# K of all tiles before V, later residual adds, and moved reciprocals, normalising items and weight gathers in a two-layer block of linear attention, causal attention and experts

## What was changed

- First stage: K of all 16 tiles, then V. K features of all tiles are kept (`kfeat`), K and V each alternate between two pairs of PSUM banks, and ScalarE instead of VectorE evacuates the transposes.
- Loads: Wv after the fifth tile's scale instead of the first, Wq and one latent weight later, Wo as soon as K is done, and the third cast behind it. The store of the pad rows moves up.
- Reciprocals of a group's denominators are computed in the last pair, ahead of that pair's copies; the "fin" items come later; LAST does all "y" items first and alternates two buffers for the transposed inputs.
- GpSimd: the last four residual adds come after three token gathers; the second half of W2 is gathered ahead of the scatter.

```diff
+    kexp = [scrF, PTb.bitcast(F32)]
+    kfeat = N2.rearrange("p (t n) -> p t n", n=1024)
...
         for t in range(NT):
-            pe.wait_ge(sm["v_tr"], TR_A + t + 1)
+            pe.wait_ge(sm["a_tr"], t + 1)
             if t == 0:
                 pe.wait_ge(sm["dWk"], 16)
-            else:
-                pe.wait_ge(sm["v_kf"], t)
+            elif t >= 2:
+                pe.wait_ge(sm["v_kf"], t - 1)
...
             ins.then_inc(sm["t_k"], 1)
-            if t == 0:
-                pe.wait_ge(sm["dWv"], 16)
-            else:
-                pe.wait_ge(sm["a_v"], t)
-            for half in range(2):
...
             if t + 2 < NT:
                 pe.wait_ge(sm["v_norm"], t + 3)
                 transpose_tile(TR_A + t + 2, aslot[t % 2])
+        pe.wait_ge(sm["dWv"], 16)
+        for t in range(NT):
+            if t < 2:
+                pe.wait_ge(sm["v_kf"], NT - 1 + t)
+            else:
+                pe.wait_ge(sm["a_v"], t - 1)
...
             if t > 0:
                 kv_tile(t - 1)
...
-            _w = [(_g - 1, "fin", j) for j in ([0, 1] if _p == 0 else range(2, 8) if _p == 1 else [])]
+            _w = [(_g - 1, "fin", j) for j in (range(2, 8) if _p == 1 else [])]
+            if _p == 0:
+                for _i in range(2):
+                    PLAN[_g, 0, 4 * _g + 2 + _i] = [(_g - 1, "fin", _i)]
...
-        ((0, 3), "rank", 0), ((0, 4), "fin", 0), ((0, 5), "fin", 1), ((0, 6), "fin", 2), ((0, 7), "fin", 3),
-        ((0, 8), "fin", 4), ((0, 9), "fin", 5), ((0, 10), "fin", 6), ((0, 11), "fin", 7),
+        ((0, 3), "rank", 0), ((0, 9), "fin", 0), ((0, 10), "fin", 1), ((0, 11), "fin", 2), ((0, 12), "fin", 3),
+        ((0, 13), "fin", 4), ((0, 14), "fin", 5), ((1, 3), "fin", 6), ((1, 4), "fin", 7),
...
-    LAST = [(3, "fin", j) for j in range(8)] + [(3, "y", x) for x in range(6)] \
-        + [(3, "zt", 0), (3, "lg", 0), (3, "y", 6), (3, "y", 7)] + [(3, k, x) for x in range(1, 4) for k in ("zt", "lg")] \
+    LAST = [(3, "fin", j) for j in range(8)] + [(3, "y", x) for x in range(8)] + [(3, "zt", 0)] \
+        + [it for x in range(1, 4) for it in ((3, "zt", x), (3, "lg", x - 1))] + [(3, "lg", 3)] \
         + [(3, "rank", 0), (3, "tb", 0), (3, "tb", 1)]
...
+            if p == 7:
+                v.wait_ge(sm["v_on"], pi)
+                v.tensor_add(out=oD[64:128, :], in0=o[64:128, 0:512], in1=oD[64:128, :])
+                v.tensor_add(out=oD[0:64, :], in0=o[0:64, 512:1024], in1=oD[0:64, :]).then_inc(sm["v_od"], 1)
+                group_reciprocals(g)
             v.tensor_copy(out=OF[0:64, p, :], in_=o[0:64, 0:512])
-            v.tensor_copy(out=OF[64:128, p, :], in_=o[64:128, 512:1024])
+            copied = v.tensor_copy(out=OF[64:128, p, :], in_=o[64:128, 512:1024])
...
+        def evacuate_inputs(t):
+            a.wait_ge(sm["t_tr"], TR_A + t + 1)
+            a.activation(out=N1v[:, 0:8, t * 128:(t + 1) * 128], in_=PSTr, func=AF.Copy).then_inc(sm["a_tr"], 1)
...
         rstd1(0)
-        g.dma_start(out=N3r[:, 8:16, :], in_=wd["aWv"].rearrange("(k p) n -> p k n", p=128)).then_inc(sm["dWv"], 16)
...
         rstd1(4)
-        g.dma_start(out=Wdkv, in_=wd["fWdkv"].rearrange("(k p) n -> p k n", p=128)).then_inc(sm["dWdkv"], 16)
+        g.dma_start(out=N3r[:, 8:16, :], in_=wd["aWv"].rearrange("(k p) n -> p k n", p=128)).then_inc(sm["dWv"], 16)
         for t in range(5, NT):
             rstd1(t)
-            if t in (6, 9, 12):
-                cast_weights((6, 9, 12).index(t))
+            if t == 8:
+                g.dma_start(out=A4r, in_=wd["aWq"].rearrange("(k p) n -> p k n", p=128)).then_inc(sm["dWq"], 16)
+            elif t == 10:
+                g.wait_ge(sm["dPad"], 32)
+                g.dma_start(out=Wdkv, in_=wd["fWdkv"].rearrange("(k p) n -> p k n", p=128)).then_inc(sm["dWdkv"], 16)
+            elif t in (12, 15):
+                cast_weights((12, 15).index(t))
+        g.wait_ge(sm["t_k"], NT)
+        g.dma_start(out=N3r[:, 0:8, :], in_=wd["aWo"].rearrange("(k p) n -> p k n", p=128)).then_inc(sm["dWo"], 16)
...
+        selector(selQ, "g_sel")
+        cast_weights(2)
         g.wait_ge(sm["t_kvacc"], NT)
-        selector(selQ, "g_sel")
...
         for qt in range(12, NT):
             input_scale(qt)
-        for qt in range(12, NT):
-            residual(qt)
...
         for i in range(3):
             tokens(i)
+        for qt in range(12, NT):
+            residual(qt)
...
+            if i + 2 < NB:
+                weights2(i + 2, 1)
             g.wait_ge(sm["v_ysc"], 2 * (i + 1))
...
-            if i + 2 < NB:
-                weights2(i + 2, 1)
```

More of the change, by code:

```diff
@@ L38 @@
     "v_cst", "v_pad", "v_bn", "v_st", "v_norm", "v_tr", "v_kf", "v_bd0", "v_kvb", "v_qb", "v_qf", "v_rc", "v_r", "v_qs", "v_res",
-    "v_pj", "v_on", "v_orc", "v_or", "v_ti", "v_ln2", "v_y", "v_z", "v_logit", "v_rt", "v_oh", "v_gd", "v_pos", "v_bld", "v_sel", "v_meta", "v_tab",
+    "v_pj", "v_on", "v_od", "v_orc", "v_or", "v_ti", "v_ln2", "v_y", "v_z", "v_logit", "v_rt", "v_oh", "v_gd", "v_pos", "v_bld", "v_sel", "v_meta", "v_tab",
     "v_ev", "v_ysc", "v_qp", "v_sg",
-    "a_r", "a_kexp", "a_v", "a_qexp", "a_den", "a_norm", "a_pj", "a_exp", "a_ss", "a_row", "a_z", "a_gx", "a_silu",
+    "a_tr", "a_r", "a_kexp", "a_v", "a_qexp", "a_den", "a_norm", "a_pj", "a_exp", "a_ss", "a_row", "a_z", "a_gx", "a_silu",
     "g_idn", "g_ep", "g_rstd", "g_sel", "g_lc", "g_ln2", "g_ws", "g_vone", "g_mask", "g_sel2", "g_ini", "g_rc", "g_zc", "g_zr", "g_res", "g_nb",
@@ L138, in build @@
     aslot = [stg[:, 0:1024], stg[:, 1024:2048]]
-    kslot = [stg[:, 2048:3072], stg[:, 3072:4096]]
+    kexp = [scrF, PTb.bitcast(F32)]
+    kfeat = N2.rearrange("p (t n) -> p t n", n=1024)
     vslot = [PTb[:, 0:1024], PTb[:, 1024:2048]]
@@ L189, in build @@
     ZB = zb + [selA, stg[:, 0:1024]]
+    ZTL = [ZT, stg[:, 1024:2048]]
     W1R = [accB[:, 0:16384], N1]
@@ L197, in build @@
     ysc = [N3[:, 4096:6144].bitcast(F32), N3[:, 6144:8192].bitcast(F32)]
-    padrow = N2[:, 0:2048]
+    padrow = WSb[:, 0:2048]
     def acc(t):
@@ L280, in transpose_tile @@
             if n > 0:
-                pe.wait_ge(sm["v_tr"], n)
+                pe.wait_ge(sm["a_tr"], min(n, NT))
+            if n > NT:
+                pe.wait_ge(sm["v_tr"], n - NT)
             for c in range(8):
@@ L292, in kv_tile @@
                 pe.matmul(out=PO0[:, j * 128:(j + 1) * 128], lhsT=vslot[t % 2][:, j * 128:(j + 1) * 128],
-                          rhs=kslot[t % 2][:, j * 128:(j + 1) * 128],
+                          rhs=kfeat[:, t, j * 128:(j + 1) * 128],
                           start=(t == 0 and j % 4 == 0), stop=(t == NT - 1 and j % 4 == 3))
             for j in range(8):
-                ins = pe.matmul(out=PS7[:, j:j + 1], lhsT=kslot[t % 2][:, j * 128:(j + 1) * 128],
+                ins = pe.matmul(out=PS7[:, j:j + 1], lhsT=kfeat[:, t, j * 128:(j + 1) * 128],
                                 rhs=cOnes[:, 0:1], start=(t == 0 and j == 0), stop=(t == NT - 1 and j == 7))
@@ L304, in tensor_program @@
         for t in range(NT):
-            pe.wait_ge(sm["v_tr"], TR_A + t + 1)
+            pe.wait_ge(sm["a_tr"], t + 1)
             if t == 0:
                 pe.wait_ge(sm["dWk"], 16)
-            else:
-                pe.wait_ge(sm["v_kf"], t)
+            elif t >= 2:
+                pe.wait_ge(sm["v_kf"], t - 1)
             for half in range(2):
                 for k in range(KD):
-                    ins = pe.matmul(out=QB[half], lhsT=N1v[:, k, t * 128:(t + 1) * 128],
+                    ins = pe.matmul(out=QB[t % 2 * 2 + half], lhsT=N1v[:, k, t * 128:(t + 1) * 128],
                                     rhs=N3r[:, k, half * 512:(half + 1) * 512], start=(k == 0), stop=(k == KD - 1))
             ins.then_inc(sm["t_k"], 1)
-            if t == 0:
-                pe.wait_ge(sm["dWv"], 16)
-            else:
-                pe.wait_ge(sm["a_v"], t)
-            for half in range(2):
[L320 to L323, removed]
             if t + 2 < NT:
@@ L326, in tensor_program @@
                 transpose_tile(TR_A + t + 2, aslot[t % 2])
+        pe.wait_ge(sm["dWv"], 16)
[4 more added lines that the diff above has]
+                pe.wait_ge(sm["a_v"], t - 1)
+            for half in range(2):
+                for k in range(KD):
+                    ins = pe.matmul(out=QB[t % 2 * 2 + half], lhsT=N1v[:, k, t * 128:(t + 1) * 128],
+                                    rhs=N3r[:, 8 + k, half * 512:(half + 1) * 512], start=(k == 0), stop=(k == KD - 1))
+            ins.then_inc(sm["t_v"], 1)
             if t > 0:
@@ L355, in tensor_program @@
             if i < 4:
-                pe.wait_ge(sm["v_kf"] if i < 2 else sm["a_v"], NT)
+                pe.wait_ge(sm["a_v"], NT - 1 if i < 2 else NT)
             else:
@@ L423, in tensor_program @@
                 pe.wait_ge(sm["g_ws"], 1)
-                pe.wait_ge(sm["v_tr"], TR_B + 4)
+                pe.wait_ge(sm["v_tr"], 4)
             elif i == 4:
@@ L429, in tensor_program @@
```

(59 more changed lines are left out.)

1 line of the change is left out of this document (removed), and 2 rows, old and new, of the table _each.

## The program it belongs to

```python
# x: (8, 2048, 1024) float32; one sequence per core
def _L0_attn_ref(x, Wq, Wk, Wv, Wo):          # 16 heads of 64
    Qf, Kf = phi(x @ Wq), phi(x @ Wk)         # phi = elu + 1
    Kv = einsum('bhlm,bhln->bhmn', Kf, V);  K1 = Kf.sum(over tokens)
    out = (Qf @ Kv) / (Qf @ K1 + 1e-6)
    return out @ Wo
def _L0_ffn_ref(x, ...):
    x = x + _mla(_rmsnorm(x, g1), ...)        # causal softmax attention, K and V from a latent of 512
    x = x + _moe(_rmsnorm(x, g2), ...)        # 8 experts of 2048, top 2, softmax gates
    return x
x = x + _L0_attn_ref(_layernorm(x), ...)
x = x + _L0_ffn_ref(_layernorm(x), ...)       # the residual is added outside too
```

## Where the time went without the edit

| | |
|---|---|
| time, median of 3 | 1616.82 us (1614.4 to 1803.33) |
| profiled execution, its own time | 1618.47 us |
| its span, slowest core | 1616.9 us (cores 1583.9 to 1616.9) |
| TensorE busy | 1394.2 us (86%) |
| VectorE, ScalarE, GpSimd busy | 37%, 34%, 26% |
| granted TensorE clock, mean of the slowest core | 0.958 |
| share of the last chain: TensorE / VectorE / DMA | 75% / 10% / 6% |

### Profiler output for the unedited kernel

One profiled execution on the slowest core, in us unless ns is written; L12 is line 12 of the kernel. 1 busy time (PEld: TensorE's weight loads), 2 busy tenths in 40 slices (PEclk: granted clock), 3 DMA queues, 4 the chain that ended last, 5 costly groups with the idle time before them and its releaser, 6 DMA issues.

```text
span 1616.9 us, 29608 instructions; the slowest of 8 cores (1583.9 to 1616.9 us)
## 1 busy us (share of the span) xinstructions
PE 1394.2 (86%) x11030; PEld 798.0 (49%) x11030; DVE 597.7 (37%) x1022; ACT 543.1 (34%) x710; POOL 427.8 (26%) x466
## 2 busy tenths in 40 slices
PE   1999968999996887996888664999999899989997
PEld 0555423444443343443343223767767576657665
DVE  2553556861245668546445364111111111111111
ACT  0334523221235556676668620111111111111111
POOL 2223000365101021020020031444444344434441
PEclk9999979999998999999999875999999999999999
DMA  9999998999999999979972355323836932973774
GB/s 192 229 108 110 113 121 100 205 168 110 170 111 108 111 142 163 113 127 155 109 142 89 115 170 177 62 57 63 249 57 203 312 61 41 321 194 60 246 200 103
DMA packets 85558, 229.78 MB, mean 142 GB/s; under 512 B 22000, under 2 KB 23024, under 8 KB 81072
## 3 DMA queue, kind: packets, MB, share of 16 engines
q0 software_dynamic: 72752, 172.59, 65.1%
q1 hardware_dynamic: 12672, 55.32, 10.9%
HBM read 520.39 MB, written 109.31 MB: 389 GB/s over the span
## 4 chain that ended last, share of the span: by engine, by line
PE 75%; DVE 10%; DMA 6%; issue 5%; ACT 3%; another core or an unknown queue 1%; DVEq 0%; POOL 0%; POOLq 0%; ACTq 0%
PE PO L603 16%; PE PSQ L587 16%; PE PSQ L454 7%; PE PO L471 5%; PE PSQ L321 3%; PE PSQ L409 3%; PE PSQ L312 3%; PE PO L489 3%; PE PSQ L388 3%; PE PSQ L361 2%; DMA N<-aWv 2%; DMA N<-wb,N 2%; PE PSQ L405 2%; PE PSQ L417 2%; PE PSQ L413 2%
## 5 line engine op out<-in xcount | busy, mean ns | idle before, releaser
L1155 ACT ACTIVATE N<-PSQ 128x1024 bf16<-128x1024 f32 (+1 forms) x320 | 277.1, 895 | 135.9 <-PE PSQ L454 66.4
L1195 ACT ACTIVATE N<-PSQ 128x512 bf16<-128x512 f32 x156 | 93.3, 598 | 504.3 <-PE PSQ L587 419.3
L454 PE MATMUL PSQ<-PTb,N 128*128 128x512 bf16 (+3 forms) x640 | 183.7, 358 | 53.6 <-ACT N L1155 31.0
L471 PE MATMUL PO<-N,accT 128*128 128x512 bf16 (+3 forms) x640 | 176.0, 358 | 3.7 <-DVE stg L930 3.6
L603 PE MATMUL PO<-accT,N 128*128 128x512 bf16 x640 | 147.9, 384 | 10.7 <-issue 5.6
L603 PE MATMUL PO<-N 128*128 128x512 bf16 x608 | 140.7, 382 | 10.8 <-issue 6.0
L587 PEld LDWEIGHTS PSQ<-WSb,accT 128*128 128x128 bf16 x2560 | 147.0, 99 | 5.7 <-issue 1.2
L587 PE MATMUL PSQ<-WSb,accT 128*128 128x128 bf16 x2560 | 148.6, 221 | 0.9 <-DVE WSb L1057 0.9
L1067 DVE TENSOR_SCALAR N<-PO,N 128x512 f32<-128x512 f32 x78 | 55.0, 747 | 241.2 <-PE PO L603 235.1
L587 PE MATMUL PSQ<-WSb,N 128*128 128x128 bf16 x2432 | 140.7, 220 | 2.6 <-DMA N<-wb,N 2.6
L587 PEld LDWEIGHTS PSQ<-WSb,N 128*128 128x128 bf16 x2432 | 139.0, 99 | 7.3 <-issue 2.8
(11 more groups left out here) (267 smaller groups left out, 1819.2 us busy)
## 6 DMA issues: line engine op xcount, KB each, us to landing
wb<-w POOLq DMA_DIRECT2D x16, 2048.0 KB, 64.5
wb<-w POOLq DMA_DIRECT2D x8, 4096.0 KB, 71.4
accT<-x SPq DMA_DIRECT2D x16, 512.0 KB, 24.1
yd<-accT SPq DMA_DIRECT2D x16, 512.0 KB, 11.6
A<-yd SPq DMA_DIRECT2D x16, 512.0 KB, 11.9
out<-A SPq DMA_DIRECT2D x16, 512.0 KB, 12.8
accT<-wb SPq DMA_DIRECT2D x1, 4096.0 KB, 15.5
N<-wb SPq DMA_DIRECT2D x1, 4096.0 KB, 16.4
```

The source lines that it names most:

```text
L454: ins = pe.matmul(out=bank[:, off:512], lhsT=N1v[:, p, kc * 128:(kc + 1) * 128], rhs=QP[p % 2][:, o * 512 + off:(o + 1) * 512], start=True ...
L471: ins = pe.matmul(out=PO[pi % 2][:, o * 512 + off:(o + 1) * 512], lhsT=accB[:, p * 3072 + kc * 192 + o * 64:p * 3072 + kc * 192 + o * 64 + ...
L1155: a.activation(out=PT[n % NP].rearrange("p (o n) -> p o n", o=2)[:, :, off:512], in_=PSQ[:, (n % 2) * 1024:(n % 2) * 1024 + 1024].rearrang ...
L1195: a.activation(out=hidT[i % 2][:, n * 512:(n + 1) * 512], in_=QB[n], func=AF.Silu).then_inc(sm["a_silu"], 1)
```

## Forecast, written ahead of the run

The prediction took the first stage to be bound by TensorE, with its start set by weights. Terms of 10 + 11 + 13 + 4 = 38 us gave 1579 us, range 1558 to 1602.

## Measured

The kernel now needs 0.95% less time.

| | before | after |
|---|---|---|
| time, median | 1616.82 us | 1602.73 us |
| ratio, 95% interval | | 0.9905 (0.9876 to 0.9935) |
| profiled execution, span of the slowest core | 1616.9 us | 1601.8 us |
| start of attention, mean of 8 cores | 488.3 us | 489.4 us |
| length of attention, mean | 430.2 us | 423.2 us |

The kernel is 14 us faster, 0.9% (1602.73 against 1616.82). The last four lines are read from the two traces; attention is counted from its first matmul to the start of its last run of matmuls, some 1.1 us before its end. Their differences, +1.1, -7.0, -8.9 and -0.4 us, add up to -15.2 us. So nothing was won ahead of attention, where the prediction had 21 of its 38 us.

The account below looks back on a forecast made before the run.

Parts of the forecast that it names:

- The items and the tail: Attention's group changes (1 to 2 us each) and the way from attention to the experts: together about 13 us gained.
- The first stage: Before attention: K of all tiles first gives Wv some 60 us to arrive; gain about 10 us.
- K then runs without a break from about 29 us: First stage: K held only by the third input tile, ScalarE having about 3.1 us of work per 4.1 us tile.
- The wait for Wo: Folding of Wo, ahead of attention: load issued when K ends, so the 11.2 us wait should vanish; gain 11 us.
- Weights that follow have room: Loads after Wo, ahead of attention: claimed to have room, within the term of 11 us.
- The experts: Expert stage: second half of W2 issued some 4 us earlier, where a 4.95 us stall stood; 4 us counted.
- The feared other side: Experts: scatters queue behind weight halves, about ten changes stall TensorE by 5 us, 1629 us; slower by over 2%: 0.04.

## Afterwards

### Why the prediction was wrong, point by point

The prediction was 1579 us with a range to 1602, from four terms: about 10 us in the first stage, 11 for the vanished wait for Wo, 13 in attention's items and between attention and the experts, and 4 in the experts. Measured were 1602.73 us, a gain of 14 us (ratio 0.9905), just outside the range.

**The main cause of the measured gain** lies in attention and behind it. Attention became 7.0 us shorter because the normalising items moved away from the places where TensorE, which runs in order, had to stand behind VectorE's slot tables (10.02 us at the start of the last query group before, 2.54 after). With the items alone put back, attention lasted 430.8 us again, against 430.2 in the kernel before and 423.2 in the changed one. Another 8.9 us came from the way to the experts (76.2 to 67.3 us as a mean). Of these, about 3.4 belong to GpSimd's adds, by a run with the adds and the W2 gather put back, and they are no net gain: the third expert block waits for a load that SyncE issues behind the stores of these adds, and took 18.4 us as a mean instead of 14.6; with the adds back it took 14.5 again on three of the four cores read. On core 1 of the result the way became 8.9 us shorter: 2.8 us where two tiny VectorE operations no longer run beside these adds, 1.3 us where the earlier reciprocals stand, and 4.7 us where the output projections now run in one piece. The last two are read from the two traces and weren't tried alone.

**The items and the tail: right.** 13 us were forecast and 15.9 measured. The items were under-sized (1 to 2 us at each of three changes, against 7.0 in all), the tail was about right (9.4 of the 13 against 8.9).

**The first stage: wrong.** The step was "K then runs without a break from about 29 us", from ScalarE's 3.1 us of work in a tile of about 4.1. K did start at 29.08 us, but two tiles took 10.25 us instead of 8.2. Busy time was counted and the loop was not: K 3.47, relu 1.03 and exponential 1.06 on ScalarE, then K features, statistics and normalising in VectorE's order, then the transposes for the next K. In the kernel before, V of the same tile filled that time; taken away, it left the loop bare. Moving statistics and normalising one tile ahead, and nothing else, gave 3.90 us a tile and ended K at 92 to 97 us instead of 108. In the change as made, Q began 10.5 us later than before (175.6 against 165.1 us).

**The wait for Wo: right by itself, worth nothing.** The 11.2 us vanished, but Q's late start had already spent them: attention began at 489.4 us as a mean, before at 488.3. The first-stage part alone left attention's start at 489 to 493 us; its time was 0.9963 of before (0.9936 to 0.9991), and where that little comes from stays open.

**"Weights that follow have room": the false step behind both.** The 16 DMA engines were busy for 90% or more of the time to about 840 us. With K's pace mended, TensorE waited 7 to 11 us for a weight of the second attention on six of eight cores, and the kernel took 1623.56 us (0.9958 of before there; the change as made had 0.9905 on the chip of the result, and the two ratios can't be ranked closely across chips). With two casts moved behind those weights as well, attention began 15 to 17 us earlier, and GpSimd then stood 84 to 92 us at the issue of one cast, its scales came late, and attention ended no earlier (914 to 923 us, against 909 to 916 with the change as made). So in neither run did the time won in the first stage last to the end of attention in full: 6 us were left as a mean with K's pace mended alone, none with the two casts moved as well. Whether it would with casts taken off the queue or spread otherwise was not tried. The Trainium skill says in "DMA: Bandwidth & Descriptors", section "Issuing engines are not separate DMA queues", that transfers run on the same 16 DMA engines whichever engine starts them. The trace agrees as far as it goes: the page counts 16 engines for all queues together, and their busy share was 1.00 to 1.05 in each stretch of 100 us from 100 to 500 us.

**The experts: 4 us forecast, 0.4 measured.** The step that failed was to take the 4.95 us of one wait for a price of the issue's place: that wait went, but TensorE's waits for transfers summed to 12.3 us on core 1 before and 12.5 after. With the W2 gather alone put back, the kernel's ratio was 0.9901 on another chip, against 0.9905; the intervals are some 5 us to either side, so the times don't show whether the gather is worth 4 us either way. The time of a block at which the expert changes varied from 15 to 27 us between cores and chips with either place. The feared other side, 50 us from scatters behind the gather, did not come as a sum: GpSimd's waits at the scatter fell from 204.7 to 104.0 us on core 1. But part of it came on that core, the slowest in both traces: what its blocks took beyond an ordinary one rose from 15 to 37 us in sum, and only because its ordinary blocks fell from 15.2 to 14.5 us did the stage keep its length (608.3 and 608.4 us).

### What to carry to other kernels

Before interleaved work is taken apart, follow the loop of the part that stays through every engine in its program order: the partner may have hidden that loop, and busy times don't show it. Where the page shows the DMA engines busy all the time for half the kernel, ask of time won there which transfer will be waited for next: here two attempts to win 15 us in the first stage left 6 us and nothing at the end of attention. Items for an engine that runs in order belong behind the point where their producer is free again; here that alone gave attention's 7 us.

### What the runs showed of the hardware

- In the run with two casts moved, GpSimd stood still at the issue of a cast for 90.05 us (84.0 to 92.0 on the eight cores), with no semaphore named in the trace ("issue"); everything behind it in its program stood too. On core 0 five casts of 2 and 4 MB were on their way when the stop began, and on every core it ended 0.2 to 0.5 us after one of them had landed. What sets the limit is open.
- The 2 MB casts on GpSimd's queue took 69.8 us from issue to landing (median of 16), and between 100 and 200 us the engines were busy all the time (share 1.00) while they moved 116 GB/s. By the fit in the Trainium skill, "DMA: Bandwidth & Descriptors", section "Anatomy of one DMA — SWDGE (gpsimd) path", one transfer of that size would take 6.8 us, an estimate. The measured time includes the queue ahead of it, so the two can't be compared as rates; but with the engines busy throughout, all transfers together came to 116 GB/s, about a quarter of the 436 GB/s in that fit.
- At expert changes TensorE can crawl for some 5 us in ones to fives, with gaps of 0.3 to 1.2 us that no wait explains; timeline of core 1 after:

```profile
1278.14 0.48 PE L601 MATMUL PSQ<-WSb,N 128*128 128x128 bf16 x5 [0.52 <-issue]
1278.89 0.22 PE L601 MATMUL PSQ<-WSb,N 128*128 128x128 bf16 x1 [0.27 <-issue]
...
1281.11 0.38 PE L601 MATMUL PSQ<-WSb,N 128*128 128x128 bf16 x4 [1.23 <-issue]
```

These bursts stand on the four cores of one die in all five traces with the W2 gather ahead of the scatter (7.5 to 12.8 us a core after, on cores 0 to 3). With the gather behind, they are all but absent (4.9 us on one core of one trace).
- With the gather behind the scatter, two cores of each of the four traces have single gaps of some 0.36 us in most blocks instead (before on cores 1 and 3: 29 and 25 gaps at W2), and their ordinary blocks take 15.1 or 15.2 us against 14.5 on the other cores; with the gather ahead no core's ordinary blocks do. Why the gather's place goes with the kind of the gap, and why on these cores, stays open.
